# Cross-attention with a mixture of experts: weight rounding shared with ScalarE, earlier index, reload by SyncE

## The edit

The high parts of the 12 weight blocks of experts 2 to 7, listed in `ACT_HIGHS`, go to ScalarE, in the attention iterations; GpSimd keeps all subtractions and does them earlier. One of the two index factors moves from GpSimd to ScalarE, and the index and gate steps move up by one or two steps. At the end SP issues all four reloads, the reloaded rows are added before the last unit's result, and the output leaves in three stores.

```diff
+        mixed_added, mixed_pool_gated = sems("mixed_added mixed_pool_gated")
-        CHOICE_AT, SECOND_AT, SPOTS_AT, CHUNKS_AT, ROWS_AT, ROOT_AT, GATES_AT, KEPT_AT = 5, 6, 7, 8, 12, 13, 16, 17
-        TANH_AT, SQUARE_AT, PLACE_AT, INVERT_AT = 11, 15, 6, 10
+        CHOICE_AT, SECOND_AT, SPOTS_AT, CHUNKS_AT, ROWS_AT, ROOT_AT, GATES_AT, KEPT_AT = 5, 6, 7, 8, 11, 12, 15, 16
+        TANH_AT, SQUARE_AT, PLACE_AT, INVERT_AT, PARTS_AT = 11, 14, 6, 8, 10
+        ACT_HIGHS_FROM = 2
+        ACT_HIGHS = {2: [(2, 0)], 3: [(2, 1), (3, 0)], 4: [(3, 1), (4, 0)], 5: [(4, 1), (5, 0)],
+                     6: [(5, 1), (6, 0)], 7: [(6, 1), (7, 0)], 8: [(7, 1)]}
-        TURN_AT = {max(KEPT_AT - 1 + 2 * m, HCH * (m + 1)): m for m in range(UNITS - 1)}
+        TURN_AT = {max(KEPT_AT - 2 + 2 * m, HCH * (m + 1)): m for m in range(UNITS - 1)}
+        OUT_TILES = [(0, HT), (HT, HT + 2), (HT + 2, TILES)]
...
             # SP: the weight loads stand earlier among the row writes
             load_w2(4)
+            load_w1(5)
             write_rows(1)
-            load_w1(5)
+            load_w2(5)
+            load_w1(6)
             write_rows(2)
-            load_w2(5)
+            load_w2(6)
+            load_w1(7)
             write_rows(3)
...
             for h in range(HALVES):
                 tt = slice(h * HT, (h + 1) * HT)
-                sp.dma_start(mixed[:, 0, tt, :], mixed_v[0, :, tt, :]).then_inc(mixed_loaded[h], 16)
-            for h in range(HALVES):
-                tt = slice(h * HT, (h + 1) * HT)
-                sp.wait_ge(out_half, h + 1)
-                sp.dma_start(out_v[:, tt, :], X1[:, tt, :]).then_inc(stored, 16)
-            sp.wait_ge(stored, 16 * HALVES)
+                for c in reversed(range(TOP_K)):
+                    sp.dma_start(mixed[:, c, tt, :], mixed_v[c, :, tt, :]).then_inc(mixed_loaded[h], 16)
+            for n, (a, b) in enumerate(OUT_TILES):
+                sp.wait_ge(out_ready, n + 1)
+                sp.dma_start(out_v[:, a:b, :], X1[:, a:b, :]).then_inc(stored, 16)
+            sp.wait_ge(stored, 16 * len(OUT_TILES))
...
             # GpSimd, split()
-                nc.gpsimd.tensor_scalar(hi[:, e, :], raw[:, u, :], 1.0, 1.0, ALU.mult, ALU.mult)\
-                    .then_inc(w_hi_done, 1)
-                pool.wait_ge(w_hi_done, n)
+                if e < ACT_HIGHS_FROM:
+                    nc.gpsimd.tensor_scalar(hi[:, e, :], raw[:, u, :], 1.0, 1.0, ALU.mult, ALU.mult)\
+                        .then_inc(w_hi_done, 1)
+                    pool.wait_ge(w_hi_done, n)
+                else:
+                    pool.wait_ge(w_hi_act_done, n - 2 * ACT_HIGHS_FROM)
...
             split_w2(2)
+            split_w1(3)
             norm2(1)
-            split_w1(3)
+            split_w2(3)
+            split_w1(4)
             norm2(2)
-            split_w2(3)
+            split_w2(4)
+            split_w1(5)
             norm2(3)
-            split_w1(4)
+            split_w2(5)
+            split_w1(6)
             norm2(4)
-            split_w2(4)
+            split_w2(6)
             norm2(5)
+            split_w1(7)
             norm2(6)
             norm2(7)
-            split_w1(5)
+            split_w2(7)
             pool.wait_ge(chunks_done, 1)
-            nc.gpsimd.tensor_scalar(row_parts[:, 0].rearrange(flat3), in_chunk[:].rearrange(flat3), token[:, 0:1], 1.0,
-                                    ALU.mult, ALU.mult).then_inc(parts_done, 1)
...
             for i in range(SPARSE):
                 fetch_rows(i)
-            for e in (6, 7):
-                split_w1(e)
-                split_w2(e)
...
             # ScalarE
+            def high_weights(e, second):
+
+                raw, hi, loaded = ((w1_raw, w1_hi, w1_loaded), (w2_raw, w2_hi, w2_loaded))[second]
+                act.wait_ge(loaded[e % 2], 16 * (e // 2 + 1))
+                nc.scalar.activation(hi[:, e, :], raw[:, e % 2, :], ACT.Copy).then_inc(w_hi_act_done, 1)
...
                 if k == 2:
                     high_q(2)
+                for e, second in ACT_HIGHS.get(k, []):
+                    high_weights(e, second)
                 for j in DRAIN_HIDDEN.get((k, FIRST), []):
                     hidden(j)
...
+                if n == PARTS_AT:
+                    act.wait_ge(chunks_done, 1)
+                    act.wait_ge(tokens_set, 1)
+                    nc.scalar.activation(row_parts[:, 0].rearrange(flat3), in_chunk[:].rearrange(flat3), ACT.Copy,
+                                         scale=token[:, 0:1]).then_inc(parts_done, 1)
-            copy_out(UNITS - 1)
-            for i in range(SPARSE):
-                act.wait_ge(mixed_done[i], 16 * SLOT_CHUNKS)
-            for h in range(HALVES):
-                tt = slice(h * HT, (h + 1) * HT)
-                act.dma_start(mixed[:, 1, tt, :], mixed_v[1, :, tt, :]).then_inc(mixed_loaded[h], 16)
-            act.wait_ge(gates_done, 1)
-            for h in range(HALVES):
+            def gate_mixed(h):
+                act.wait_ge(gates_done, 1)
                 act.wait_ge(mixed_loaded[h], 16 * TOP_K)
                 for t in range(h * HT, (h + 1) * HT):
                     last = nc.scalar.activation(mixed[:, 1, t, :], mixed[:, 1, t, :], ACT.Copy,
                                                 scale=gate_of[:, 1, t:t + 1])
                 last.then_inc(mixed_gated, 1)
+            gate_mixed(0)
+            copy_out(UNITS - 1)
+            gate_mixed(1)
...
             # VectorE: add_mixed(0), add_mixed(1), then
+            def combine_last():
+                m = UNITS - 1
+                dve.wait_ge(y_turned, m + 1)
+                dve.wait_ge(mixed_added, 1)
+                turned_y = y_turn_bank.rearrange("p (t e) -> p t e", e=EMB)
+                for j in range(HT):
+                    t = half_of(m) * HT + j
+                    at = t * EXPERTS + expert_of(m)
+                    last = nc.vector.scalar_tensor_tensor(
+                        out=X1[:, t, :], in0=turned_y[:, j, :], scalar=gate[:, at:at + 1], in1=X1[:, t, :],
+                        op0=ALU.mult, op1=ALU.add)
+                    if j % 2 == 1:
+                        last.then_inc(out_ready, 1)
```

More of the change, by code:

```diff
@@ L230, in xattn_moe @@
         w2_loaded = sems("w2_loaded0 w2_loaded1")
-        w_hi_done, w1_split, w2_split = sems("w_hi_done w1_split w2_split")
+        w_hi_done, w_hi_act_done, w1_split, w2_split = sems("w_hi_done w_hi_act_done w1_split w2_split")
         up_done, gelu_done, h_hi_done, h_hi_dve_done, h_done, down_done = sems(
@@ L236, in xattn_moe @@
             "xe_turned xe_hi_done xe_done y_out y_turned y_used")
-        mixed_gated, mixed_first, out_half, stored = sems("mixed_gated mixed_first out_half stored")
+        mixed_gated, mixed_first, out_ready, stored = sems("mixed_gated mixed_first out_ready stored")
+        mixed_added, mixed_pool_gated = sems("mixed_added mixed_pool_gated")
         mixed_done = sems(" ".join(f"mixed_done{i}" for i in range(SPARSE)))
@@ L358, in _ @@
             load_w2(4)
+            load_w1(5)
             write_rows(1)
-            load_w1(5)
+            load_w2(5)
+            load_w1(6)
             write_rows(2)
-            load_w2(5)
+            load_w2(6)
+            load_w1(7)
             write_rows(3)
[L364 to L370, removed]
             load_w2(7)
+            for t in range(HT, TILES):
+                write_rows(t)
             for i in range(SPARSE):
@@ L405, in _ @@
             link(nc.gpsimd.iota(small_i[:, 0:1], [[0, 1]], base=0, channel_multiplier=1))
-            link(nc.gpsimd.tensor_copy(token[:], small_i[:, 0:1]))
+            nc.gpsimd.tensor_copy(token[:], small_i[:, 0:1]).then_inc(tokens_set, 1)
             pool.wait_ge(consts_set, 1)
@@ L493, in _ @@
             split_w2(2)
+            split_w1(3)
             norm2(1)
-            split_w1(3)
+            split_w2(3)
+            split_w1(4)
             norm2(2)
-            split_w2(3)
+            split_w2(4)
+            split_w1(5)
             norm2(3)
-            split_w1(4)
+            split_w2(5)
+            split_w1(6)
             norm2(4)
-            split_w2(4)
+            split_w2(6)
             norm2(5)
+            split_w1(7)
             norm2(6)
             norm2(7)
-            split_w1(5)
+            split_w2(7)
             pool.wait_ge(chunks_done, 1)
-            flat3 = "p j n e -> p (j n e)"
-            nc.gpsimd.tensor_scalar(row_parts[:, 0].rearrange(flat3), in_chunk[:].rearrange(flat3), token[:, 0:1], 1.0,
-                                    ALU.mult, ALU.mult).then_inc(parts_done, 1)
             nc.gpsimd.tensor_tensor(row_parts[:, 1], in_chunk[:],
@@ L514, in _ @@
                 .then_inc(parts_done, 1)
-            split_w2(5)
             def fetch_rows(i):
@@ L670, in _ @@
                     high_xe(XE_HIGH_AT[n])
-            copy_out(UNITS - 1)
-            for i in range(SPARSE):
-                act.wait_ge(mixed_done[i], 16 * SLOT_CHUNKS)
```

(20 more changed lines are left out.)

## The program it belongs to

```python
x = x + attention(layernorm(x), ctx)                 # two batches of 512 tokens
xt = layernorm(x).reshape(1024, 128)
logits = xt @ Wg                                     # 8 experts
idx1, idx2 = the two largest; w1, w2 = their gates, made to sum to 1
pos1, pos2 = place of the token in its expert's list; keep1, keep2 = pos < C
xe[idx, pos] = xt                                    # gather by expert
h = gelu(xe @ W1 + b1)                               # 128 -> 512
ye = h @ W2 + b2                                     # 512 -> 128
out = x + ye[idx1, pos1] * w1 * keep1 + ye[idx2, pos2] * w2 * keep2
```

## Baseline

| | |
|---|---|
| median of 3 runs | 146.8 us (146.68 to 147.0) |
| the profiled execution | 147.27 us, span 145.5 us |
| TensorE busy | 124.7 us (86%) |
| VectorE busy | 107.5 us (74%) |
| ScalarE busy | 89.2 us (61%) |
| GpSimd busy | 92.8 us (64%) |
| GpSimd: a rounding `w_hi`, line 467; a subtraction `w_lo`, line 470 | 0.62 us; 1.28 us |
| GpSimd: last of five splits ends; first `norm2` starts | 30.19 us; 30.27 us |
| VectorE: residual behind it, at 32.81 us, had waited for TensorE | 0.81 us |

### One profiled run, no edit

One profiled execution on the slowest core, in us unless ns is written; L12 is line 12 of the kernel. 1 busy time (PEld: TensorE's weight loads), 2 busy tenths in 40 slices (PEclk: granted clock), 3 DMA queues, 4 the chain that ended last, 5 costly groups with the idle time before them and its releaser, 6 DMA issues.

```text
span 145.5 us, 2957 instructions
## 1 busy us (share of the span) xinstructions
PE 124.7 (86%) x1053; PEld 96.5 (66%) x1053; DVE 107.5 (74%) x234; ACT 89.2 (61%) x167; POOL 92.8 (64%) x132
## 2 busy tenths in 40 slices
PE   6689688769999998999989999999999999997400
PEld 2247557648787777877758888888878778784200
DVE  1458986979999757729895499998976847668372
ACT  4236235423353478649976969787879787792160
POOL 8647999996797784270093778778977575573000
PEclk9969999999999999999999999999999999999955
DMA  3995001443233322112002133346101010000724
GB/s 91 264 349 176 0 7 74 147 144 113 61 103 90 97 81 68 36 36 77 0 0 72 36 54 43 61 47 48 6 0 36 19 37 18 8 9 0 219 70 144
DMA packets 15773, 10.69 MB, mean 73 GB/s; under 512 B 1440, under 2 KB 14368, under 8 KB 15760
## 3 DMA queue, kind: packets, MB, share of 16 engines
q1 hardware_dynamic: 13392, 8.14, 18.8%
q0 software_dynamic: 1024, 1.49, 6.7%
q10 hardware_dynamic: 1344, 0.89, 2.2%
HBM read 7.39 MB, written 3.74 MB: 76 GB/s over the span
## 4 chain that ended last, share of the span: by engine, by line
PE 48%; DVE 16%; POOL 16%; issue 4%; ACT 2%; DMA 2%; ACTq 0%; DVEq 0%
PE bank L1021 7%; PE score L1021 7%; PE bank L1023 7%; PE bank L1022 6%; PE score L1022 6%; PE score L1023 6%; POOL w_lo L470 4%; PE bank L1260 4%; DVE shifted L762 3%; DVE h_lo L804 2%; POOL xrow L485 2%; POOL w_hi L467 2%; DMA shifted<-mixed_rows 2%; DVE mx L751 2%; POOL Xb L445 2%
## 5 line engine op out<-in xcount | busy, mean ns | idle before, releaser
L804 DVE TENSOR_TENSOR h_lo<-score,h_hi 128x512 fp32r<-128x512 f32 x48 | 32.4, 687 | 9.7 <-ACT h_hi L621 9.0
L614 ACT ACTIVATE score<-score,pb 128x512 f32<-128x512 f32 x48 | 31.6, 661 | 9.8 <-PE score L1023 8.6
L600 ACT ACTIVATE probs<-bank 128x512 f32<-128x512 f32 x24 | 13.5, 596 | 22.9 <-PE bank L1092 22.9
L621 ACT ACTIVATE h_hi<-score 128x512 fp32r<-128x512 f32 x40 | 24.0, 599 | 1.3
L470 POOL TENSOR_TENSOR w_lo<-w_raw,w_hi 128x512 fp32r<-128x512 f32 x16 | 20.5, 1283 | 1.3
L541 POOL DMA_INDIRECT mixed_rows<-xn,row_of x16 | 15.9, 991 | 8.4 <-issue 4.4
L1021 PE MATMUL bank<-h_hi,w_lo 128*128 128x512 f32 x48 | 19.3, 403 | 1.8 <-DVE h_lo L804 1.8
L1023 PE MATMUL bank<-h_hi,w_hi 128*128 128x512 f32 x48 | 18.9, 394 | 0.0
L1022 PE MATMUL bank<-h_lo,w_hi 128*128 128x512 f32 x48 | 18.8, 391 | 0.0
L1092 PE MATMUL bank<-cst,shifted 128*128 128x128 f32 x96 | 13.5, 277 | 0.7 <-ACT probs L600 0.7
L1021 PE MATMUL score<-x_hi,w_lo 128*128 128x512 f32 x32 | 13.8, 430 | 0.0
(11 more groups left out here) (160 smaller groups left out, 261.2 us busy)
## 6 DMA issues: line engine op xcount, KB each, us to landing
w_raw<-in_w SPq DMA_DIRECT2D x16, 256.0 KB, 2.9
x_rows<-xrow SPq DMA_DIRECT2D x17, 64.0 KB, 1.6
mixed_rows<-y_sb SPq DMA_DIRECT2D x4, 256.0 KB, 5.3
X<-in_x SPq DMA_DIRECT2D x2, 256.0 KB, 4.3
shifted<-mixed_rows SPq DMA_DIRECT2D x2, 256.0 KB, 2.9
shifted<-mixed_rows ACTq DMA_DIRECT2D x2, 256.0 KB, 3.2
out<-X SPq DMA_DIRECT2D x2, 256.0 KB, 2.3
mixed_rows<-xn,row_of POOLq DMA_INDIRECT x16, 2.2
```

Of the source, the lines that this page charges most:

```text
L600: nc.scalar.activation(probs[:, t % 2, j * QUAD * P:(j + 1) * QUAD * P], turned_bank[u % 2][:], ACT.Exp, scale=SCALE).then_inc(exp_done, 1)
L614: nc.scalar.activation(score[:, r, :], score[:, r, :], ACT.Gelu, bias=B("b1")[:, at:at + 1]).then_inc(gelu_done, 1)
L621: nc.scalar.activation(h_hi[:, r, :], score[:, r, :], ACT.Copy).then_inc(h_hi_done, 1)
L804: nc.vector.tensor_tensor(h_lo[:, r, :], score[:, r, :], h_hi[:, r, :].bitcast(f32), ALU.subtract).then_inc(h_done, 1)
```

## Measured

Run time went up by 2.8%.

The changed kernel takes 151.23 us (median of 4 runs, 150.56 to 152.24) against 146.9 us before (median of 4 runs): ratio 1.0275, 95% interval 1.0233 to 1.0316. It is slower by 4.3 us between the medians, and the direction was forecast. The size was not (147.4 us, at most 148.5).

The account below looks back on a forecast made before the run. VectorE sets the pace from about 34 to 48 us, TensorE is full from about 62 to 133, then a reload chain ends it. 146.8 + 1.8 - 1.0 = 147.6, called 147.4 us for some absorption; range 145.7 to 148.5.

Parts of the forecast that it names:

- The one that was forecast: Attention iterations five to nine: weight roundings ahead of x2's delay VectorE, 1.9 us plus 0.5, less 0.6; net 1.8 later.
- The step that failed: TensorE's full stretch, about 62 to 133 us: the earlier index does not shorten it, as no transposition of gathered rows waits.
- The third term: Kernel end: SP issues all four reloads, first half lands near 136.9 instead of 138.8; about 1.0 us saved.
- The rival named in the prediction: Attention iterations: the x2 delay is absorbed in VectorE's order, leaving 145.2 us; chance of faster 0.30.

## Afterwards

### Why the prediction was right in direction and too low

Two causes of about the same size made the kernel slower, and the prediction had one of them. The one that was forecast, and the largest single part, is the place of the weight roundings on ScalarE: between the last exponential of an attention iteration and the rounding of x2, the normalised tile whose low part VectorE subtracts next. VectorE waited 0.43 us there in each of four tiles, the tiles were 5.17 us apart instead of 4.64, and the ninth iteration lost another 0.5 us. With the same roundings behind the x2 rounding the kernel took 148.99 us instead of 151.23; the same move on the kernel with the index and gate steps put back took it from 148.81 to 146.63 us. That is 2.2 us both times.

By traces (the time of VectorE's sixth subtraction `h_lo` in the expert work), the order costs 2.68 us, and the rounding taken off GpSimd gives 0.60 us back: 2.1 us net, where the prediction said 1.8. This term had the right mechanism, and its size was 0.3 us off; a small part is in its own figures, which give a loss of 0.45 us per tile (39.69 against 39.24 us) where it reckoned with 0.48. The 0.60 us holds for traces whose clock fell early; between two traces at full clock it was 1.04 us.

The step that failed is the one on the stretch from about 62 to 133 us, in which TensorE is full. The prediction said that the earlier index does not shorten it, and entered nothing for the index and gate steps that the change moves up. It asked whether a wait would go away and found none. It did not ask what the moved steps would make TensorE wait for, and left the gate steps out altogether. But the stretch got longer: from the sixth `h_lo` to the issue of the reload it took 69.96 us instead of 68.19 us, 1.8 us more by traces. With the gate steps and the inversion of the index put back, the kernel took 148.81 us instead of 151.23, and 146.63 instead of 148.99 us with the roundings moved too: 2.4 us by medians. Two waits of TensorE arose:

- Gate steps one step sooner put VectorE's gate computation, the capacity gates and the first combination right behind one another, while TensorE turns the next output at the same step: a wait of 0.94 us, 1.3 us of the way to the end by traces. With the gate steps put back the median fell by 0.75 us, from 151.23 to 150.48 us.
- The inversion at step 8 instead of 10 needs a factor that GpSimd works out while VectorE still compares (1.22 us). TensorE waited 1.34 us for it, where it had waited 0.67 us for another reason. The factor took 1.54 us beside the comparison instead of 0.62 us behind it, but that alone did no harm: it took as long with the inversion back at step 10, and TensorE did not wait. By traces the earlier inversion costs 0.5 us. By medians the price is not settled: 1.7 us with the inversion put back beside the gate steps (150.48 to 148.81 us), nothing on a kernel without the two other waits (146.63 to 146.52 us, though three of ten runs stood near 148.1).

The third term, 1.0 us saved at the end, was mis-sized: the changed end alone on the kernel before gave 0.2 us (146.92 to 146.70 us, ratio 0.9983, 0.9968 to 0.9998). The first half of the reload landed about 4.0 us after its issue, not 3.3, and VectorE needed 5.2 us from there, not 5.0. So its last operation ended 9.17 us after the issue, against 9.15 us before. What the earlier landing gave (1.3 us) went to the last unit's sum of 1.13 us, which had run while VectorE waited for the reload and now came behind it. Only the smaller last store gained, by 0.5 us in the trace.

The sum from traces is 2.1 + 1.3 + 0.5 - 0.2 = 3.7 us, that is 150.6 us, where two of the four runs lie (150.56 and 150.63), though these two were not traced. The profiled run (151.83 us) had a half clock between 17 and 23 us, which cost it 1.16 us against a trace with the same program up to there, whose clock fell earlier, at 8 to 11 us. The fourth run (152.24 us) was not traced. With roundings behind, gate steps and inversion put back, the kernel took 146.63 us, ratio 0.9969 (0.9931 to 1.0007): the three are the loss. That the direction was right is owed to the forecast term; by medians 2.4 of the 4.6 us between the changed kernel and this one came from steps that the prediction had at nothing.

The rival named in the prediction, that VectorE's order absorbs the delay (145.2 us), did not happen: VectorE's instructions around it stand in the same order in both traces, and none passed the waiting subtraction.

### What to carry to other kernels

Work moved to a less busy engine goes behind what another engine waits for, not ahead of it: of 12 copies of 0.6 us, nine stood ahead of an x2 rounding and cost 2.2 us by medians; a few lines further down VectorE's waits for that rounding were those of the kernel before. A step moved up in one engine's program has to be checked against what it needs from the others at that moment; a consumer that did not wait before may wait then. And a chain shortened at its head gains only if the work put behind it is not as long.

### What the runs showed of the hardware

- A GpSimd multiplication of 0.62 us took 1.54 us beside a VectorE comparison of 1.22 us, and ended 0.49 us after it; it took 1.54 us in all six traced kernels that had these two side by side. In the two others it began behind the comparison and took 0.62 us, beside VectorE subtractions.
- TensorE's granted clock falls at different moments, or not at all, in programs that are the same there: 0.50 from 17 to 23 us in the changed kernel and 0.52 from 8 to 11 us with its gate steps put back; 0.53 from 8 to 11 us in the kernel before and full with only its end changed; full from the start to past 70 us with the roundings put behind. Read in stretches of 0.4 us around the falls of two traces (changed kernel, and roundings put behind), it was at one of two levels, 1.00 or 0.50, but for the stretches in which it changed; means between them are stretches that hold both. The Trainium skill, "TensorE: Matmul & The Clock Gate", Part 1: The HAM clock gate, gives the two levels as 2.4 and 1.2 GHz.
- Once the clock fell behind a wait of 1.34 us, in which TensorE was busy for 0.86 us of 2.00; in three other traces with the same wait it did not. That fall cost 1.5 us (71.43 against 69.96 us for the same work). Between two traces of a program that is the same up to there, an early fall at about 8 to 12 us cost 0.2 us (65.41 against 65.21 us at the sixth `h_lo`), between two others 0.7 us (64.81 against 64.15 us).
